# Routing iteration of an attention and feed-forward kernel: scores laid out on 32 partitions, rounds in the linear domain on VectorE

### Which function is being tuned?

```python
def coor_descent(s, n_iters, k, eps):          # n_iters 50, k 576, eps 1
    a, b = zeros_like(s[..., :1]), -s
    for _ in range(n_iters):
        a = eps * (log(k) - logsumexp((s + b) / eps, axis=-1, keepdims=True))
        b = -relu(s + a)
    return exp((s + a + b) / eps)
...
s = einsum('bnd,d->bn', x, routing_token)
scores = coor_descent(s, 50, 576, 1.0)
selected_scores, selected_indices = top_k(scores, 512)
routed = take_along_axis(x, selected_indices[..., None], axis=1)
routed_out = feedforward(routed, gamma_h, w1_h, b1_h, w2_h, b2_h)
heavy_out = zeros_like(x).at[batch, selected_indices].set(routed_out)
return light_out + heavy_out
```

### What was edited?

The scores are turned once by TensorE, to 32 partitions x 128 columns (a batch on eight partitions). Exp is taken of the scores less a base once in seven rounds. A round is then three dependent VectorE instructions: the minimum of the exponentials and the level, with its sum along the row; a 32x32 transpose of that sum; and a product with a mask of the own batch, with its sum. Ln and a new base follow after seven rounds. The maximum over a batch is taken the same way, without GpSimd. The rounds are written out rather than looped. The chosen scores are stored from 32 partitions, in rows of 128, and turned back by TensorE. Four high parts of the weights are taken by ScalarE during the rounds, and VectorE takes two low parts ahead of the ranking instead of four.

```diff
-            pool.wait_ge(top_part, 1)
-            pool.partition_all_reduce(top[:, :], top1[:, :], P, bass.bass_isa.ReduceOp.max).then_inc(top_ready, 1)
...
-            with act.Fori(0, LOOPS // UNROLL) as loop:
-                for u in range(UNROLL):
-                    act.wait_ge(shifted, i + 1)
-                    act.activation(e[:, :], zs[:, :], ACT.Exp).then_inc(exped, 1)
-                    act.wait_ge(summed, i + 1)
-                    act.activation(lg[:, :], ps[:, 0:B], ACT.Ln, scale=1.0 / EFFECTIVE_K).then_inc(logged, 1)
+            for r in range(BASES):
+                act.wait_ge(lowered, r + 1)
+                act.activation(e[:, :], above[:, :], ACT.Exp).then_inc(exped, 1)
+                if r < RAWS:
+                    src, hi, lo = pieces[r]
+                    act.wait_ge(w_loaded[r], 16)
+                    act.activation(hi, raw_piece(r), ACT.Copy).then_inc(w_hi, 1)
+                act.wait_ge(levelled, (r + 1) * PER_BASE)
+                act.activation(lg[:, :], level[:, :], ACT.Ln, scale=float(2 ** LIFT)).then_inc(logged, 1)
...
-                    pe.matmul(ps[:, 0:B], ones[:, :], part[:, :], start=True, stop=True).then_inc(summed, 1)
+            pe.transpose(ps[0:cols, 0, 0:P], scores[:, :], ident[:, :]).then_inc(flat_turned, 1)
+            pe.wait_ge(chosen_done, 1)
+            pe.transpose(ps[:, 1, 0:cols], chosen[:, :], ident[0:cols, 0:cols]).then_inc(sel_turned, 1)
...
-                sp.dma_start(score_row.rearrange("(n p) -> p n", p=P), sel[:, :]).then_inc(row_out, 16)
+            sp.dma_start(score_row.rearrange("(n p) -> n p", p=P), chosen[:, :]).then_inc(row_out, 16)
...
-                    dve.tensor_tensor(by_batch(zc), by_batch(scores), each(neg_a), ALU.min).then_inc(cut, 1)
-                    dve.tensor_tensor(shift[:, :], top[:, :], neg_a[:, :], ALU.min).then_inc(cut, 1)
-                    dve.tensor_tensor(by_batch(zs), by_batch(zc), each(shift), ALU.subtract).then_inc(shifted, 1)
-                    dve.wait_ge(exped, i + 1)
-                    dve.tensor_reduce(part[:, :], by_batch(e), AX.X, ALU.add).then_inc(parted, 1)
-                    dve.wait_ge(logged, i + 1)
-                    dve.tensor_tensor(neg_a[:, :], lg[:, :], shift[:, :], ALU.add).then_inc(stepped, 1)
+                dve.tensor_scalar(above[:, :], flat[:, :], now, HEADROOM, ALU.subtract, ALU.min
+                                  ).then_inc(lowered, 1)
+                dve.wait_ge(exped, r + 1)
+                for u in range(PER_BASE):
+                    i = r * PER_BASE + u
+                    dve.wait_ge(levelled, i)
+                    dve.tensor_scalar(least[:, :], e[:, :], level[:, :] if u else 1.0, None, ALU.min, ALU.add,
+                                      accum_out=part[:, :]).then_inc(parted, 1)
+                    dve.wait_ge(parted, i + 1)
+                    dve.transpose(spread[:, :], part[:, :].broadcast_to([cols, cols])).then_inc(spread_done, 1)
+                    dve.wait_ge(spread_done, i + 1)
+                    dve.tensor_tensor_reduce(out=own[:, :], in0=spread[:, :], in1=same_flat,
+                                             scale=1.0 / EFFECTIVE_K, scalar=0.0, op0=ALU.mult, op1=ALU.add,
+                                             accum_out=level[:, :]).then_inc(levelled, 1)
+                dve.wait_ge(logged, r + 1)
+                dve.scalar_tensor_tensor(out=base[:, (r + 1) % 2:(r + 1) % 2 + 1], in0=lg[:, :],
+                                         scalar=-LIFT * float(np.log(2.0)), in1=now,
+                                         op0=ALU.add, op1=ALU.add).then_inc(based, 1)
...
-            for n in range(RAWS):
+            for n in range(2):
                 split_lo(dve, n)
...
-            for n in range(RAWS, len(pieces)):
+            for n in range(2, len(pieces)):
                 split_lo(dve, n)
```

More of the change, by code:

```diff
@@ L1235, in scatter_tokens, with route @@
                                 in_=ranks["pay"][:, n, :], in_offset=None).then_inc(scattered, 16)
-def route(nc, scores, score_row, slots, w1, w2, weights, ranks):
+ROUNDS = ITERS - 1
+PER_BASE = 7
+BASES = ROUNDS // PER_BASE
+HEADROOM = 60.0
+LIFT = 16
+def route(nc, scores, score_row, slots, w1, w2, weights, ranks, consts):
+    ident = consts["ident"]
     cols = B * NT_B
@@ L1245, in route @@
         sem = lambda name: ctx.enter_context(nc.semaphore("d_" + name))
-        ones = sb("ones", [P, P])
         before, sel, pay, counts = (ranks[n] for n in ("before", "sel", "pay", "counts"))
[L1248 to L1253, removed]
+        flat = sb("flat", [cols, P])
+        same = sb("same", [cols, B, NT_B])
+        apart = sb("apart", [cols, cols])
+        top1, top = sb("top1", [cols, 1]), sb("top", [cols, 1])
+        base = sb("base", [cols, 2])
+        above = sb("above", [cols, P])
+        e = sb("e", [cols, P])
+        least = sb("least", [cols, P])
+        part = sb("part", [cols, 1])
+        spread = sb("spread", [cols, cols])
+        own = sb("own", [cols, cols])
+        level = sb("level", [cols, 1])
+        lg = sb("lg", [cols, 1])
+        chosen = sb("chosen", [cols, P])
         one_minus = sb("one_minus", [P, cols])
@@ L1257, in route @@
         raw = sb("raw", [P, RAWS, 4, CH])
[L1258 to L1269, removed]
+        ps = ctx.enter_context(nc.psum_tensor("d_ps", [P, 2, CH], F32))
+        same_made, before_made, ids_ready = (sem(n) for n in ("same_made", "before_made", "ids_ready"))
+        flat_turned, flat_ready, apart_ready = (sem(n) for n in ("flat_turned", "flat_ready", "apart_ready"))
+        top_made = sem("top_made")
+        based, lowered, exped = (sem(n) for n in ("based", "lowered", "exped"))
+        parted, spread_done, levelled, logged = (sem(n) for n in ("parted", "spread_done", "levelled", "logged"))
+        chosen_cut, chosen_done, sel_turned, sel_done, minus_done, weight_done = (
+            sem(n) for n in ("chosen_cut", "chosen_done", "sel_turned", "sel_done", "minus_done", "weight_done"))
         row_out, row_in = sem("row_out"), sem("row_in")
@@ L1286, in split_lo @@
             dve.tensor_tensor(lo, raw_piece(n), f32(hi), ALU.subtract).then_inc(w_lo, 1)
-        LOOPS, UNROLL = ITERS - 1, 7
         FIRST_NEG_A = float(np.log(np.float32(N)) - np.log(np.float32(EFFECTIVE_K)))
@@ L1293, in _ @@
         def _(pool):
-            pool.memset(ones[:, :], 1.0).then_inc(ones_ready, 1)
-            pool.memset(before[:, :], 1.0).then_inc(before_zero, 1)
-            pool.wait_ge(before_zero, 1)
+            pool.memset(same[:, :, :], 1.0).then_inc(same_made, 1)
+            pool.wait_ge(same_made, 1)
+            pool.affine_select(out=same[:, :, :], in_=same[:, :, :], compare_op=ALU.is_ge, fill=0.0, base=0,
+                               pattern=[[-NT_B, B], [0, NT_B]], channel_multiplier=1).then_inc(same_made, 1)
+            pool.wait_ge(same_made, 2)
+            pool.affine_select(out=same[:, :, :], in_=same[:, :, :], compare_op=ALU.is_ge, fill=0.0,
+                               base=NT_B - 1, pattern=[[NT_B, B], [0, NT_B]],
+                               channel_multiplier=-1).then_inc(same_made, 1)
+            pool.memset(before[:, :], 1.0).then_inc(before_made, 1)
+            pool.wait_ge(before_made, 1)
             pool.affine_select(out=before[:, :], in_=before[:, :], compare_op=ALU.is_gt, fill=0.0, base=0,
-                               pattern=[[-1, P]], channel_multiplier=1).then_inc(before_ready, 1)
+                               pattern=[[-1, P]], channel_multiplier=1).then_inc(before_made, 1)
             pool.iota(pay[:, :, 0].bitcast(I32), pattern=[[P, cols]], base=0,
                       channel_multiplier=1).then_inc(ids_ready, 1)
-            pool.wait_ge(top_part, 1)
-            pool.partition_all_reduce(top[:, :], top1[:, :], P, bass.bass_isa.ReduceOp.max).then_inc(top_ready, 1)
             pool.wait_ge(weight_done, 1)
@@ L1313, in _ @@
             nc.scalar.preload_act_table_set("natural_log_exp_and_others")
-            with act.Fori(0, LOOPS // UNROLL) as loop:
-                for u in range(UNROLL):
-                    i = loop * UNROLL + u
-                    act.wait_ge(shifted, i + 1)
-                    act.activation(e[:, :], zs[:, :], ACT.Exp).then_inc(exped, 1)
-                    act.wait_ge(summed, i + 1)
-                    act.activation(lg[:, :], ps[:, 0:B], ACT.Ln, scale=1.0 / EFFECTIVE_K).then_inc(logged, 1)
-            act.wait_ge(sa_min, 1)
-            act.activation(sel[:, :], sa[:, :], ACT.Exp).then_inc(sel_done, 1)
-            for n, (src, hi, lo) in enumerate(pieces):
+            for r in range(BASES):
[7 more added lines that the diff above has]
+                act.activation(lg[:, :], level[:, :], ACT.Ln, scale=float(2 ** LIFT)).then_inc(logged, 1)
+            act.wait_ge(chosen_cut, 1)
+            act.activation(chosen[:, :], above[:, :], ACT.Exp).then_inc(chosen_done, 1)
+            for n in range(RAWS, len(pieces)):
```

(48 more changed lines are left out.)

### What did one profiled run look like?

One profiled execution on the slowest core, in us unless ns is written; L12 is line 12 of the kernel. 1 busy time (PEld: TensorE's weight loads), 2 busy tenths in 40 slices (PEclk: granted clock), 3 DMA queues, 4 the chain that ended last, 5 costly groups with the idle time before them and its releaser, 6 DMA issues. The chain is left out here.

```text
span 2919.4 us, 50206 instructions
## 1 busy us (share of the span) xinstructions
PE 2537.4 (87%) x15650; PEld 2235.9 (77%) x15650; DVE 2083.6 (71%) x3880; ACT 1809.0 (62%) x3275; POOL 523.1 (18%) x548
## 2 busy tenths in 40 slices
PE   3799999999999999999999999998588521789998
PEld 2689889889988988988998898897467420578776
DVE  5589789879968978987996897897588435542222
ACT  3588778868867877886886887787345312111110
POOL 0012112202211220210221122031122001150110
PEclk7899999999999999999999999999799755899999
DMA  8321311122122121111212212111434302130000
GB/s 320 137 73 24 95 43 50 27 73 81 20 90 75 23 94 58 36 36 64 81 21 89 78 20 94 66 29 28 166 139 149 130 0 65 41 87 1 30 29 15
DMA packets 117508, 202.63 MB, mean 69 GB/s; under 512 B 34416, under 2 KB 46192, under 8 KB 114032
## 3 DMA queue, kind: packets, MB, share of 16 engines
q1 hardware_dynamic: 103472, 163.52, 17.5%
q0 software_dynamic: 8960, 21.02, 2.6%
q10 hardware_dynamic: 4800, 14.68, 1.3%
HBM read 154.96 MB, written 44.22 MB: 68 GB/s over the span
## 5 line engine op out<-in xcount | busy, mean ns | idle before, releaser
L590 DVE TENSOR_TENSOR b_ptlo<-b_ps,b_pthi 128x512 fp32r<-128x512 f32 x1024 | 660.3, 685 | 75.3 <-ACT b_pthi L521 70.2
L521 ACT ACTIVATE b_pthi<-b_ps 128x512 fp32r<-128x512 f32 x1024 | 596.1, 598 | 134.7 <-PE b_ps L689 105.1
L689 PE MATMUL b_ps<-ident,b_probs 128*128 128x128 f32 x4096 | 592.5, 273 | 5.3 <-DVE b_ptlo L590 3.2
L704 PE MATMUL b_ps<-b_pthi,b_vs 128*128 128x256 f32 x2048 | 587.2, 312 | 7.3 <-DVE b_ptlo L590 7.3
L510 ACT ACTIVATE b_probs<-b_probs,b_lowest 128x1024 f32<-128x1024 f32 x512 | 585.0, 1143 | 12.1 <-DVE b_lowest L577 12.0
L704 PE MATMUL b_ps<-b_ptlo,b_vs 128*128 128x256 f32 x2048 | 521.0, 280 | 0.0
L689 PEld LDWEIGHTS b_ps<-ident,b_probs 128*128 128x128 f32 x4096 | 474.3, 140 | 42.9 <-DVE b_ptlo L590 6.3
L704 PEld LDWEIGHTS b_ps<-b_pthi,b_vs 128*128 128x128 f32 x2048 | 386.1, 189 | 17.2 <-DVE b_ptlo L590 10.8
L704 PEld LDWEIGHTS b_ps<-b_ptlo,b_vs 128*128 128x128 f32 x2048 | 388.2, 190 | 5.3
L577 DVE CUSTOM_DVE_ANT_0 b_probs<-b_ps,b_mask_add,b_lowest 128x1024 f32<-128x1024 f32 x256 | 327.6, 1280 | 43.6 <-DVE b_lowest L577 41.3
L669 PE MATMUL b_ps<-b_ks,b_qhi 128*128 128x512 f32 x1024 | 329.4, 403 | 8.6 <-DVE b_lowest L577 8.6
(11 more groups left out here) (165 smaller groups left out, 3764.2 us busy)
## 6 DMA issues: line engine op xcount, KB each, us to landing
raw<-ctxT SPq DMA_DIRECT2D x18, 1024.0 KB, 5.9
b_mask_in<-mask SPq DMA_DIRECT2D x64, 256.0 KB, 3.9
b_raw<-ctxT SPq DMA_DIRECT2D x16, 1024.0 KB, 6.9
w_hi_heads<-w_split SPq DMA_DIRECT2D x8, 1536.0 KB, 10.1
w_lo_heads<-w_split SPq DMA_DIRECT2D x8, 1536.0 KB, 13.5
c_o_raw<-attT SPq DMA_DIRECT2D x10, 1024.0 KB, 7.9
a_xin<-x SPq DMA_DIRECT2D x8, 1024.0 KB, 6.6
xnT<-a_xt ACTq DMA_DIRECT2D x8, 1024.0 KB, 4.2
```

Source lines behind the costliest of these rows:

```text
L521: act.activation(pthi[:, g % RING, :], ps[:, TB + g % TBANKS, :], ACT.Copy).then_inc(pt_hi, 1)
L590: dve.tensor_tensor(ptlo[:, g % RING, :], ps[:, TB + g % TBANKS, :], f32(pthi[:, g % RING, :]), ALU.subtract).then_inc(pt_lo, 1)
L689: last = pe.transpose(ps[:, TB + g % TBANKS, m * NB + nt * P:m * NB + (nt + 1) * P], probs[:, j % 2 * NT + nt, col:col + P], ident[:, :])
L704: last = pe.matmul(ps[:, OB, 0:NB], vs[:, 2 * d + m, j % HALF, :], pt[:, v % RING, m * NB:(m + 1) * NB], start=(d == 0 and m == 0 and pt i ...
```

### How fast was the old version?

| what | us |
|---|---|
| median of 3 runs | 2919.73 (2919.05 to 2920.11) |
| span of the profiled execution | 2919.4 |
| busy, TensorE / VectorE / ScalarE / GpSimd | 2537.4 / 2083.6 / 1809.0 / 523.1 |
| stretch 2334 to 2435 us (rounds): busy TensorE / VectorE / ScalarE | 28.60 / 39.13 / 19.50 |
| granted TensorE clock in that stretch | 0.50 |

### What was expected?

The prediction took the routing stage's chain of small dependent instructions, which the heavy stage waits for, as the bound: 2919.7 - 10 - 50 - 13 + 2 + 4 = 2852.7, so 2853 us, range 2838 to 2872.

### Did it help?

New time over old: 0.9737, so faster.

| | before | after |
|---|---|---|
| median of 4 runs, us | 2919.92 (2919.05 to 2920.98) | 2843.21 (2840.95 to 2846.60) |
| ratio | | 0.9737 (95% interval 0.9723 to 0.975) |
| span of the profiled execution, us | 2919.4 | 2843.8 (an execution of 2845.4) |

The kernel is faster by 76.7 us, 2.6%. Cutting both spans at the same events shows where it went; each number in the first two columns is the difference of two starts in one timeline.

The account below looks back on a forecast made before the run.

Parts of the forecast that it names:

- the start: Routing start, first VectorE reduction to first cut: 12.0 us would become about 2 with a TensorE transpose; gain 10.
- the rounds: The 49 routing rounds: 101.8 us would become 52, at about 0.9 a round plus seven base changes; gain 50.
- the store: Column-wise store of chosen scores in 4-byte pieces: 15.6 us would become 2.5 in 32 rows of 512 bytes; gain 13.
- the tail: After the ranking: two more low parts beside GpSimd's scatter, with two weight loads waiting for them; cost 2 us.
- unknown forms: Allowance of 4 us for step forms no row shows (transpose, masked product) and for fetching the written-out rounds.
- What is taken off the routing chain comes off the time: Routing stage: a chain of small dependent instructions, nothing beside it, the heavy stage waiting for its list; savings shorten the total.
- The strongest way to the other side: Rounds: three new steps at about 0.8 us each, not 0.3; round 2.4 us, total some 2925 us; slower given 0.03.

### Why was the prediction right, and what in it was not?

The forecast was 2853 us within 2838 to 2872, as 2919.7 less 10 for the start, 50 for the rounds and 13 for the store, plus 2 for the tail and 4 for unknown forms. Measured was 2843.2 us.

**The main cause is the rounds**: 49 of them took 101.8 us before and 47.9 after, 53.9 of the 75.6 us between the two profiled executions, and most of that is Exp, Ln and their hand-overs (each step waits for the one before it, mostly on another engine), which 42 of the rounds no longer have. The runs split the 53.9 into three parts, in us from the first cut to the last (89.7 and 81.3 are 49 times the 1.83 and 1.66 us of a round, from one trace each):

| | sum by transpose and masked product on VectorE | sum by a 32x32 product on TensorE |
|---|---|---|
| Exp and Ln once in seven rounds | 47.85 (the changed kernel) | 41.08 |
| Exp and Ln in every round, less the wait for four high parts | 89.7 | 81.3 |
| kernel before (old layout, 128x128 product) | | 101.8 |

- The layout of 32 partitions x 128 columns, with the round rewritten for it, gave 20.5 us (101.8 to 81.3). Most of it is the TensorE step, which with a 32x32 matrix and one column takes 0.30 us from weight load to the next engine instead of 0.63 with a 128x128 matrix and four columns, 16 us over 49 rounds. Another 1.2 us is the loop before, in which every seventh round took 2.25 us instead of 2.05; the rest is three cuts and shifts that became one (0.52 us to the start of Exp, then 0.31), less a longer Exp and sum.
- Leaving Exp, Ln, the cut and the new base out of 42 rounds gave 40.2 us with the sum as a small product (81.3 to 41.08), and 41.9 with the sum on VectorE (89.7 to 47.85). With these put back in every round, and the sum left on VectorE, the kernel took 2887.1 us in one run, 43.9 more.
- Moving the sum from TensorE to VectorE *cost* 6.8 us in the changed kernel: with the sum put back on TensorE, as a product with the small mask, a round took 0.70 us instead of 0.83 and the kernel 2835.5 us (four runs, all below the changed kernel's).

The three add up: 20.5 + 40.2 - 6.8 = 53.9.

The prediction, point by point:

- *What is taken off the routing chain comes off the time*: held. Putting the column-wise store back alone brought the time to 2857.7 us in one run, 14.5 more; the ranking then began 19.8 us after the store's issue instead of 5.4, 14.5 more as well. With the sum back on TensorE the rounds took 6.8 us less and the kernel 7.7 less.
- *The start costs 12.0 us and will cost 2, gain 10*: held by the two traces; it fell to 1.77, gain 10.3, and no run puts GpSimd's maximum back alone. The maximum on GpSimd itself was 0.39 us; 10.6 us of issue stood ahead of it (`2332.20 0.39 POOL L1303 PARTITION_ALL_REDUCE d_top<-d_top  x1 [10.58 <-issue]`). The page "GPSIMD Engine Reference" of the Trainium skill, section "2.1 Instruction dispatch", says that the first call to a freshly loaded kernel pays about 6 us for loading its code. The trace agrees in that two MODIFY_POOL_CONFIG instructions (2321.6 us) stand ahead of the wait, but the wait is 10.6 us; what fills it no run here shows.
- *A round will be about 0.9 us and a base 1.1, gain 50*: the mechanism was right, the size a little low. The step with a sum over 128 columns took 0.38 us (0.39 was read from the trace before), the transpose 0.23 (as supposed), the masked product 0.22 rather than 0.28; a base cost 0.99. The gain was 53.9.
- *The store will fall from 15.6 to 2.5 us, gain 13*: 1.41 us, gain 14.2. The row's load landed after 3.8 us instead of 4.5, covered by the two low parts, another 0.6.
- *Two more low parts beside the scatter cost 2 us*: the only cost that was foreseen, and mis-sized: 4.0 us. With all four low parts back ahead of the ranking the stretch from the scatter's first issue to the heavy stage's first load fell from 21.6 to 17.9 us (17.6 before the change), and the kernel took 2846.1 us, within the changed kernel's spread: the 3.7 us that the stretch gives back are taken by a ranking that starts 4.4 us later. In the four other traces with two ahead of the ranking the stretch is 20.0 to 21.3 us, so the cost is 2.4 to 3.7 there; the issues fall differently against the last two low parts, but no run tests that this is the reason. An issue of the scatter takes 0.97 us alone and up to 2.9 beside a low part. The page "SBUF — State Buffer" of the Trainium skill, section "SBUF: two separate sides", says that a VectorE instruction with two SBUF inputs and a GpSimd instruction that reads SBUF exclude each other for a whole instruction. The trace agrees on GpSimd's side: the issues that start beside a subtraction of two SBUF tiles are those that last longer, and the two longest both end 0.84 us after their subtraction does. That VectorE is kept waiting in turn does not show: four subtractions take 8.89 us beside the scatter, and two take 4.42 without it.
- *Forms that no row shows, and fetching the written-out rounds, cost 4 us*: nothing of it was found. The rounds follow one another without a gap; this allowance and the 3.9 us more from the rounds are the two largest parts of the distance between 2853 and 2843.
- *The strongest way to the other side was steps of 0.8 us each*: the slowest is 0.38.

In all, the three gains came out 6.0 us above their estimates (with the row's load), the cost 2.0 above its own, and the allowance of 4 was not needed; the profiled execution's other stages give another 0.5. That is 8.5 of the 9.5 us by which 2843.2 lies under the sum of 2852.7; the rest is within the spread of the changed kernel's runs, 2841 to 2847.

### What carries over to other kernels?

In a chain of small dependent instructions, first ask which steps and hand-overs a change of the arithmetic can leave out altogether (here 40 of the 53.9 us), and only then where the rest should run. Price a small step by the shape it will have, not by the one it has: the TensorE step took 0.63 us with a 128x128 matrix and four columns, and 0.30 with a 32x32 matrix and one, less than the 0.45 of the two VectorE steps that replaced it. A store of single elements in a chain, and a cross-partition call on GpSimd with a long issue ahead of a short instruction, are worth a look in any profile with a wait of ten microseconds beside them.

### What did the runs show of the hardware that was not expected?

TensorE, at a granted clock of 0.50 (its 1.2 GHz level) in the rounds of all these kernels, took 134 ns for a 32x32 fp32 weight load and 310 ns for a 128x128 one, and each fp32 product came as two loads and two multiplications; from the weight load of such a product to the start of its reader it was 0.30 against 0.63 us, with one column against four. At the same clock the single load of a transpose took 0.10 us for 128 partitions x 32 columns and 0.18 for 32 x 128. The page "TensorE: Matmul & The Clock Gate" of the Trainium skill, section "LDWEIGHTS (loading the stationary operand)", says that the columns and not the rows set this, so that a load of 32x128 takes as long as one of 128x128. Between the two transposes the trace agrees; the 310 ns of a 128x128 load in a product against the 176 of the 32x128 one in a transpose do not fit it, and no run here compares the rows alone. A sum that is written out beside its main result appeared as a second instruction of 0.07 us on VectorE, and the next dependent one started 0.03 to 0.04 us after it. A 32x32 fp32 transpose on VectorE took 0.20 us.
